# Value products in 2-byte types, with the third part of the values as a 64-column stationary tile

### What does this kernel compute?

```python
k = keys @ Wk.T + bk;        gk = key_grid @ Wgk.T + bgk
v = values @ Wv.T + bv;      gv = key_grid @ Wgv.T + bgv
# k, gk and v, gv joined along the keys: 256 + 256 = 512 keys; 16 heads of 64
att = jnp.einsum('bhqd,bhdk->bhqk', q, k_new) * scale
att_k = jnp.where(attention_mask, -jnp.inf, att[..., :nk])
att = jax.nn.softmax(jnp.concatenate([att_k, att[..., nk:]], axis=-1), axis=-1)
out = jnp.einsum('bhqk,bhkd->bhqd', att, v_new)      # the value products
x = x + (out @ Wo.T + bo)
x = x + ffn(layernorm(x))
```

### What does the change do?

The values are kept as three bf16 parts instead of two fp32r parts. ScalarE makes the first, GpSimd subtracts it from the value, makes the second, and subtracts again for the third. The turned fp16 probabilities go into the products as they are; the widening is gone, and the factor 1 / P_SCALE moves to the sum of the two halves. A head has twelve matmuls: for each of four key tiles the first two value parts (128 columns) times the high probabilities, the third value part (64 columns) times the high probabilities, and the first two value parts times the low probabilities. The buffers of the fp16 probabilities, turned and not turned, hold two pairs of heads in place of one. The order of work on all engines and the assignment of the PSUM banks are laid out anew.

```diff
-TURNING = 2 * QT
+TURNING = 4 * QT
...
-        v_hl = sb("v_hl", [P, 2, KT, GH, 2 * DK], F32R)
+        v_parts = sb("v_parts", [P, 2, KT, GH, 4 * DK], BF16)
...
-        pt = sb("pt", [P, 2, 2, KT, S], F32R)
...
-        pt16 = sb("pt16", [P, TURNING, 2 * KT, P], F16)
+        pt16 = sb("pt16", [P, 2, QT, 2, 2, KT, P], F16)
...
+            def kv_hi_of(c, kind, n):
...
+                else:
+                    v = v_source(c, kind, n)
+                    pool.wait_ge(v_first_done, c.through((kind, n), V_KINDS))
+                    nc.gpsimd.tensor_tensor(v, v, v_columns(kind, n, 0), ALU.subtract).then_inc(kv_hi_part, 1)
+
+            def v_second(c, kind, n):
+                if (kind, n) in c.chunks:
+                    wait_apart(pool, "pool", kv_hi_part, c.through((kind, n), KV))
+                    nc.gpsimd.tensor_scalar(v_columns(kind, n, 1), v_source(c, kind, n), 1.0, 0.0,
+                                            ALU.mult, ALU.add).then_inc(v_second_done, 1)
...
+                else:
+                    pool.wait_ge(v_second_done, c.through((kind, n), V_KINDS))
+                    nc.gpsimd.tensor_tensor(v_columns(kind, n, 2), v_source(c, kind, n), v_columns(kind, n, 1),
+                                            ALU.subtract).then_inc(kv_ready, 1)
-
-            def convs(c, h, t):
-                if c.has_head(h) and widener(h, t) == "pool":
...
-                for by in ("pool", "act"):
-                    if by in (widener(h, 0), widener(h, 1)):
-                        pe.wait_ge(conv_done[by], c.widened(by, h, QT - 1))
...
+                for t in range(QT):
+                    pe.wait_ge(p16_turned[slot(h, t)], c.turned(h) + 16)
+                n_done = 0
                 for kt in range(KT):
-                    for part in range(2):
-                        last = mm(ps_o[:, h % 2, 0:S], v_hl[:, n % 2, kt, i, :], pt[:, h % 2, part, kt, :],
-                                  start=(kt == 0 and part == 0), stop=(kt == KT - 1 and part == 1))
+                    for v_cols, part in ((slice(0, P), 0), (slice(P, P + DK), 0), (slice(0, P), 1)):
+                        n_done += 1
+                        rows = slice(0, v_cols.stop - v_cols.start)
+                        last = mm(ps_o[rows, h % 2, 0:S], v_parts[:, n % 2, kt, i, v_cols],
+                                  pt16[:, h // 2 % 2, :, h % 2, part, kt, :],
+                                  start=(n_done == 1), stop=(n_done == 3 * KT))
...
-                    nc.scalar.copy(o_lo[:, h % 2, :], ps_o[DK:P, h % 2, 0:S]).then_inc(olo_done[h % 2], 1)
-
-            def convs(c, h, t):
-                if c.has_head(h) and widener(h, t) == "act":
...
+                    nc.scalar.activation(o_lo[:, h % 2, :], ps_o[DK:P, h % 2, 0:S], ACT.Copy,
+                                         scale=1.0 / P_SCALE).then_inc(olo_done[h % 2], 1)
+
+            def v_first(c, kind, n):
+                if (kind, n) in c.chunks:
+                    act.wait_ge(chunk_free[BANK[kind, n]], c.through((kind, n)))
+                    nc.scalar.copy(v_columns(kind, n, 0), v_source(c, kind, n)).then_inc(v_first_done, 1)
...
-                    V.tensor_tensor(dst, ps_o[0:DK, e, 0:S], o_lo[:, e, :], ALU.add).then_inc(o_done[e], 1)
+                    V.scalar_tensor_tensor(out=dst, in0=ps_o[0:DK, e, 0:S], scalar=1.0 / P_SCALE,
+                                           in1=o_lo[:, e, :], op0=ALU.mult, op1=ALU.add).then_inc(o_done[e], 1)
```

More of the change, by code:

```diff
@@ L184, in tile, with turned @@
         return 2 * QT * self.pair(h) + 2 * t + h % 2
-    def widened(self, engine, h, t):
-        tiles = WIDENED[engine]
-        return len(tiles) * (self.b + h // H) + sum(tile <= (h % H, t) for tile in tiles)
+    def turned(self, h):
+        return 16 * (H // 4 * self.b + h // 4)
     def has_head(self, h):
@@ L286, in xattn_ffn_kernel @@
         lo16_done = sem("lo16_done")
-        conv_done = {e: sem(f"conv_done_{e}") for e in ("act", "pool")}
+        v_zeros = sem("v_zeros")
+        v_first_done = sem("v_first_done")
+        v_second_done = sem("v_second_done")
         first_moved = sem("first_moved")
@@ L391, in slot, with v_columns, v_source @@
         def slot(h, t):
[L393 to L398, removed]
+            return h // 2 % 2 * 2 * QT + 2 * t + h % 2
+        def v_columns(kind, n, part):
+            i = int(kind[1])
+            v = v_parts[:, n % 2, 2 * i:2 * i + 2, :, :].rearrange("p k h d -> p (k h) d")
+            return v[:, :, part * DK:(part + 1) * DK]
+        def v_source(c, kind, n):
+            return kv_out[:, c.turn((kind, n)), :].rearrange("p (k d) -> p k d", d=DK)
         def some(value):
@@ L478, in turns @@
                     return
-                if some(c.head(h) - 1):
-                    by = widener(h - 2, t)
-                    wait_apart(sp, "sp", conv_done[by], c.widened(by, h - 2, t))
+                if some(c.pair(h) - 1):
+                    wait_apart(sp, "sp", o_full[h % 2], c.pair(h) - 1)
                 wait_apart(sp, "sp", lo16_done, c.tile(h, t) + 1)
-                sp.dma_start_transpose(pt16[:, slot(h, t), :, :],
+                sp.dma_start_transpose(pt16[:, h // 2 % 2, t, h % 2, :, :, :].rearrange("p a k s -> p (a k) s"),
                                        p16[:, slot(h, t), :, :].rearrange("p a k -> p (a k)")
@@ L525, in _ @@
             load_weight("gk", 2)
-            turns(f, 2, 0)
-            load_mask(f, 3)
-            turns(f, 3, 0)
+            turns(p, 17, 1)
+            load_x(f)
+            turns(p, 18, 0)
             weight_split("v", 0)
@@ L531, in _ @@
             load_weight("v", 2)
-            turns(f, 2, 1)
+            turns(p, 19, 0)
+            load_mask(p, 11)
+            turns(p, 18, 1)
             weight_split("k", 2)
             load_weight("gv", 2)
-            load_ctx(f)
-            turns(f, 3, 1)
+            turns(p, 19, 1)
             turns(f, 4, 0)
-            load_x(f)
             turns(f, 5, 0)
+            load_mask(p, 12)
             turns(f, 4, 1)
-            load_mask(f, 4)
+            turns(f, 5, 1)
             load_mask(f, 5)
-            turns(f, 5, 1)
             turns(f, 6, 0)
             turns(f, 7, 0)
+            load_ctx(f)
+            load_mask(f, 6)
             turns(f, 6, 1)
@@ L571, in _ @@
             turns(f, 16, 0)
+            load_mask(f, 10)
             turns(f, 17, 0)
-            load_mask(f, 10)
             turns(f, 16, 1)
-            def batch(c):
[L577 to L582, removed]
+            turns(f, 17, 1)
+            turns(f, 18, 0)
+            turns(f, 19, 0)
+            load_mask(f, 11)
+            load_mask(f, 12)
+            turns(f, 18, 1)
+            turns(f, 19, 1)
+            def batch(c):
+                load_x(c)
                 turns(c, 4, 0)
+                load_mask(c, 5)
                 turns(c, 5, 0)
                 turns(c, 4, 1)
-                load_mask(c, 4)
                 turns(c, 5, 1)
-                load_mask(c, 5)
+                load_side(c)
                 turns(c, 6, 0)
-                load_x(c)
                 turns(c, 7, 0)
                 turns(c, 6, 1)
+                load_mask(c, 6)
+                turn_quantised(c)
                 turns(c, 7, 1)
-                load_mask(c, 6)
                 turns(c, 8, 0)
+                load_ctx(c)
                 turns(c, 9, 0)
-                load_side(c)
+                load_mask(c, 7)
                 turns(c, 8, 1)
                 turns(c, 9, 1)
-                load_mask(c, 7)
                 turns(c, 10, 0)
@@ L618, in batch @@
                 turns(c, 17, 0)
+                load_mask(c, 10)
+                turns(c, 16, 1)
+                turns(c, 17, 1)
+                load_mask(c, 11)
                 store(c)
-                turns(c, 16, 1)
-                load_mask(c, 10)
+                turns(c, 18, 0)
+                turns(c, 19, 0)
+                turns(c, 18, 1)
+                load_mask(c, 12)
+                turns(c, 19, 1)
             with sp.Fori(1, B - 1) as b:
@@ L990, in scores @@
                 needed = [("q", n), ("k0", n)] if a == 0 else [("k1", n)]
+                banks = [SCORE_BANK[h % H // 2, t, e] for e in range(2)]
+                waited = [bank for bank, users in zip(banks, after) for user in users
+                          if user is None or isinstance(user[0], str)]
                 if t == 0:
@@ L994, in scores @@
                         if ready[0] == "q":
-                            pe.wait_ge(chunk_free[BANK[ready]], through(ready))
+                            if BANK[ready] not in waited:
+                                pe.wait_ge(chunk_free[BANK[ready]], through(ready))
                         else:
                             pe.wait_ge(kv_ready, through(ready, KV))
-                banks = [SCORE_BANK[h % H // 2, t, e] for e in range(2)]
```

(329 more changed lines are left out.)

563 lines of the change are left out of this document (229 added, 334 removed), and 18 rows, old and new, of tables (BANK, SCORE_BANK).

### Where does the old version spend its time?

One profiled execution on the slowest core, in us unless ns is written; L12 is line 12 of the kernel. 1 busy time (PEld: TensorE's weight loads), 2 busy tenths in 40 slices (PEclk: granted clock), 3 DMA queues, 4 the chain that ended last, 5 costly groups with the idle time before them and its releaser, 6 DMA issues.

```text
span 2555.2 us, 66293 instructions
## 1 busy us (share of the span) xinstructions
PE 2264.4 (89%) x16128; PEld 1929.4 (76%) x16128; DVE 2233.1 (87%) x5280; ACT 2399.7 (94%) x5456; POOL 1935.6 (76%) x2050
## 2 busy tenths in 40 slices
PE   5798988989998899988989888999989899988995
PEld 5677877777777777777778777787777787777774
DVE  7889888989888998888988889888889888898886
ACT  6999999999999999999999999999999999999995
POOL 4687777877778877778877778777788777787774
PEclk8999999999999999999999999999999999999998
DMA  6776666676666666666666666766666666667674
GB/s 177 137 136 137 134 139 138 138 142 134 136 135 138 138 140 133 138 133 141 134 137 133 140 139 133 143 129 138 132 142 135 139 134 134 137 132 143 131 128 89
DMA packets 1178192, 347.95 MB, mean 136 GB/s; under 512 B 1106992, under 2 KB 1176624, under 8 KB 1178160
## 3 DMA queue, kind: packets, MB, share of 16 engines
q1 hardware_dynamic: 1178160, 347.59, 67.2%
HBM read 66.40 MB, written 8.39 MB: 29 GB/s over the span
## 4 chain that ended last, share of the span: by engine, by line
PE 35%; ACT 19%; issue 15%; DVE 14%; DMA 9%; SPq 8%; ACTq 1%; DVEq 0%; POOL 0%; POOLq 0%
PE ps_work L893 11%; PE ps_work L977 9%; PE ps_work L1009 7%; PE ps_o L1026 7%; ACT ps_work L1208 7%; DMA pt<-p 5%; SPq L483 5%; DVE p L1681 4%; ACT p L1225 4%; DVE ps_work L1666 4%; DMA x_sb<-x_dram 3%; ACT pt L1241 3%; ACT kv_out L1193 2%; SPq L434 2%; DVE kv_out L1592 1%
## 5 line engine op out<-in xcount | busy, mean ns | idle before, releaser
L713 POOL TENSOR_SCALAR pt<-pt 128x1024 fp32r<-128x1024 f16 x512 | 547.4, 1069 | 344.3 <-DMA pt<-p 305.1
L1681 DVE SCALAR_TENSOR_TENSOR p<-ps_work,recips,p 128x512 f16<-128x512 f32 x1024 | 750.5, 743 | 39.6 <-ACT p L1225 37.9
L1225 ACT ACTIVATE p<-ps_work,recips 128x512 f16<-128x512 f32 x1024 | 671.5, 686 | 41.9 <-DVE recips L1674 28.1
L1208 ACT ACTIVATE ps_work<-ps_work,neg_max 128x512 f32<-128x512 f32 x1024 | 678.7, 664 | 25.9 <-DVE neg_max L1666 17.3
L1666 DVE CUSTOM_DVE_ANT_1 ps_work<-ps_work,mask_sb 128x512 f32<-128x512 f32 x896 | 605.7, 702 | 61.9 <-PE ps_work L1009 53.2
L1026 PE MATMUL ps_o<-pt,v_hl 128*128 128x256 f32 x4096 | 592.8, 291 | 66.9 <-ACT pt L1241 30.9
L1026 PEld LDWEIGHTS ps_o<-pt,v_hl 128*128 128x128 f32 x4096 | 528.1, 193 | 127.7 <-issue 110.7
L1241 ACT ACTIVATE pt<-pt 128x1024 fp32r<-128x1024 f16 x512 | 538.3, 1061 | 25.4 <-DMA pt<-p 17.4
L1009 PE MATMUL ps_work<-k_hi,q_hi 64*128 64x512 f32 x1024 | 257.3, 498 | 143.3 <-DVE p L1681 122.6
L705 POOL TENSOR_TENSOR k_lo<-kv_out,k_hi 128x512 fp32r<-128x512 f32 x256 | 339.0, 1324 | 16.1
L705 POOL TENSOR_TENSOR v_hl<-kv_out,v_hl 128x512 fp32r<-128x512 f32 x256 | 329.7, 1288 | 15.7
(11 more groups left out here) (120 smaller groups left out, 5613.2 us busy)
## 6 DMA issues: line engine op xcount, KB each, us to landing
mask_sb<-mask_dram SPq DMA_DIRECT2D x256, 128.0 KB, 2.5
pt<-p SPq DMA_TRANSPOSE x1024, 3.1
x_sb<-x_dram SPq DMA_DIRECT2D x32, 256.0 KB, 3.0
side_raw<-side_t_dram SPq DMA_DIRECT2D x32, 256.0 KB, 3.0
scr_b<-ctx_t_dram SPq DMA_DIRECT2D x32, 256.0 KB, 3.1
out_dram<-y SPq DMA_DIRECT2D x31, 256.0 KB, 2.3
wo_sb<-wo_t_dram SPq DMA_DIRECT2D x1, 1024.0 KB, 6.2
z<-xq SPq DMA_TRANSPOSE x64, 2.4
```

The costliest lines, as they stand in the source:

```text
L713: nc.gpsimd.tensor_scalar(dst, src, 1.0 / P_SCALE, 1.0, ALU.mult, ALU.mult).then_inc(conv_done["pool"], 1)
L1208: nc.scalar.activation(s, s, ACT.Exp, bias=neg_max[:, h % HEADS, t:t + 1], scale=-1.0, accum_out=sums[:, h % HEADS, t:t + 1]).then_inc(exp ...
L1225: nc.scalar.activation(p16[:, slot(h, t), 0, :], ps_work[:, SCORE_BANK[h % H // 2, t, h % 2], :], ACT.Copy, scale=recips[:, h % HEADS, t:t ...
L1681: V.scalar_tensor_tensor(out=p16[:, slot(h, t), 1, :], in0=ps_work[:, SCORE_BANK[h % H // 2, t, h % 2], :], scalar=recips[:, h % HEADS, t: ...
```

### What were the times without the change?

| quantity | value |
|---|---|
| time, median of three | 2559.98 us (2559.11 to 2560.72) |
| the profiled execution: its time and its span | 2556.95 us, 2555.2 us |
| TensorE matmuls busy | 2264.4 us, 89% |
| TensorE weight loads busy | 1929.4 us, 76% |
| VectorE busy | 2233.1 us, 87% |
| ScalarE busy | 2399.7 us, 94% |
| GpSimd busy | 1935.6 us, 76% |
| mean granted TensorE clock | 0.981 of full speed |
| transposing DMAs of the probabilities | 1024, median 3.1 us to landing |

### Faster or slower?

New time over old: 1.1033, so slower.

The changed kernel takes 2823.96 us (median of four runs, 2822.84 to 2828.76) against 2560.35 us before in the same comparison. The ratio is 1.1033, with a 95% interval of 1.1014 to 1.1052: it is about 10% slower.

The account below looks back on a forecast made before the run. TensorE was to set the end, over 95% busy: 2,264 + 260 + 410 = 2,934 us, lowered to a forecast of 2,870 us for group tails and the faster 2-byte pace; range 2,540 to 3,040 us.

Parts of the forecast that it names:

- ScalarE and GpSimd are relieved: Without 512 widening copies on each, ScalarE (94% before) and GpSimd fall well under 85%; of no use, as it lies beside the path.
- The change of shape at 0.10 us: TensorE's value products: eight changes between 128-column and 64-column tiles a head, 0.8 us a head, about 410 us in all.
- The four more products a head: TensorE's value products: twelve a head at the old 0.126 us apiece, 0.50 us more a head, about 260 us in all.
- the faster pace: 2-byte value products on TensorE may run nearer the 2.4 GHz column rate, saving at most a third of the 260 us.
- The sum: TensorE's work after the change: 2,264 us busy before, plus 260 us and 410 us, makes 2,934 us.
- the tails of groups: TensorE: the sum counts tails of groups that run together when the engine has less idle time; no size given.
- The other side: A change of columns costs nothing visible: TensorE needs some 2,264 + 200 us, kernel near 2,490 us; chance of faster 0.24.

### Why was the prediction right?

**Main cause.** The kernel became slower because each 64-column product stands between two products on the full array, and TensorE loses 0.11 us whenever the shape of its array changes: eight times a head, 4,096 times in all. With the same twelve products and the third part loaded as 128 columns, 64 of them zeros, the kernel took 2496.93 us instead of 2823.96 us, and was 2.5% faster than the one before. The products were busy for 1196.5, 853.8 and 742.0 us with eight changes a head, with two (the four 64-column products in a row, one run, 2525.31 us) and with none (full tiles), which is 0.11 us a change at either step. The Trainium skill states ("TensorEngine Tiling (Array Packing)", section Key Properties): "Changing tiling mode (not just tile) drains the TensorE." The runs agree that it is the change that costs, and not the narrow tile; that the lost time is a drain is the page's reading, as no row of the trace names it.

**ScalarE and GpSimd are relieved, and here it is of no use.** The prediction said that without the widening both fall well under 85% and that this lies beside the path. ScalarE fell from 94% to 74%, GpSimd from 76% to 58%, and TensorE went from 89% to 98% busy, with 92% of the chain of waits. This step held. ScalarE's busy time fell by 299.8 us. Its own rows would give 380.6 us (538.3 us of widening less 157.7 us for the first value part), but its instructions overlap less than before.

**What made the padded kernel faster than the one before is not separated.** With the third part loaded as 128 columns TensorE has 93.4 us more to do than in the kernel before (2357.8 against 2264.4 us) and waits less (135.8 against 290.8 us idle); its mean granted clock is 0.993 instead of 0.981. The change also brought deeper buffers and a new order of work, and no run takes these apart from the relief of ScalarE and GpSimd.

**The change of shape at 0.10 us.** The prediction read one late start of 0.10 us, from the score products on half the rows to the value products, and took it for columns as well: 410 us. Measured were 454.5 us, 0.111 us a change. The mechanism was right and the size nearly so. Nothing in the trace of before showed a change of columns, though, and the price came from a single pair of lines: that it came out so close is in part luck.

**The four more products a head.** This term was mis-sized: 260 us were forecast, from a pace of 0.126 us apiece as before. In a head's group of twelve on full tiles, 1.48 us with a last product of 0.27 us, the 2-byte products run at (1.48 - 0.27) / 11 = 0.110 us. All of them on the full array are busy for 742.0 us, only 149.2 us more than the eight fp32r ones a head at 592.8 us. The forecast allowed the faster pace at most a third off this term, and it was 43%. The slip is in the sum: 256 columns at 2.4 GHz are 0.107 us, and so much less than 0.126 us on each of 6,144 products is about 120 us, 46% of 260, since the eight products that were there before run faster too.

**The sum.** 592.8 + 149.2 + 454.5 is 1196.5 us for the value products. The rest of TensorE's busy time fell by 96.1 us (from 1671.6 to 1575.5 us). Two things make up most of it. The prediction named the first, without a number: the tails of groups. TensorE's busy time lay in 436 separate stretches before and in 43 after, as counted in the traces, and each ends in a tail of about 0.16 us (a matmul of 0.28 us less the pace of 0.12 us), which is some 63 us. It did not name the second, the clock: the mean granted share was 0.981 before and 0.993 after. Of TensorE's busy time 79.5 us lay at the lower of the two levels (1.2 and 2.4 GHz) before and 17.2 us after. The projections' products start 0.213 us apart there and 0.119 us apart at the higher level, so some 27 us went with it, an estimate. Before the stretch at the lower level that began at 1023.0 us in the kernel before, TensorE had paused twice for 0.9 us, on VectorE and ScalarE. TensorE ended at 2772.0 us instead of the 2,934 us of the sum, and the time at 2824 us instead of 2,870 us. The pace and the rest were less than was summed, by 111 and 96 us, and the changes of shape 44 us more; part of the difference the forecast had taken off by feel.

**The other side.** The prediction gave about 2,490 us for a kernel in which a change of columns costs nothing. The kernel with the third part on the full array is that case, and took 2497 us. That the numbers meet is luck: the prediction gave TensorE some 2,464 us of work there and next to no idle time, and the trace has 2357.8 us of work and 135.8 us idle, with TensorE at only 30% of the chain. Against the changed kernel its busy time fell by 414.2 us and the time by 327 us, since the idle time grew from 49.1 to 135.8 us. VectorE was at 89%, and 28% of the chain was its own: once TensorE has room, the waits between the engines count as well. They showed again when the third part was left out: the kernel took 2518.03 us in its one run, although TensorE had 173.9 us less to do than with full tiles.

**A rival that fell.** One might blame the narrow weight load. The Trainium skill states ("TensorEngine Tiling (Array Packing)", section Restrictions and Gotchas) that column tiling excludes Fast Weight Load. The traces agree so far as 64-column loads took 110 ns, and 128-column loads 98 ns. But with all twelve products narrow (one run, which leaves out the second value part) the loads stayed behind the matmuls: 746.1 us busy against 742.0 us. The load is dearer, and that is not where the time went.

### What carries over to other kernels?

Half the columns are not half the time: a narrow stationary tile between full ones costs two changes of the array's shape, here 0.22 us, and saves nothing. With the same 256 moving columns, twelve narrow products took as long as twelve full ones. Fill the tile with zeros to the full width (2497 us here), or put tiles of one shape in a row (2525 us, one run); the twelve products of one head differed by 0.9 us between the worst order and the full tiles. And before taking work from the busiest engine, see what the change gives to the next one: TensorE had 291 us of idle time in 2555 us, and the change gave it 508 us more to do.

### What did the runs show of the hardware that was not expected?

A change of shape shows in no wait of the matmuls: TensorE counts as busy. Only the row of the weight loads has it, as gaps on both sides of each 64-column load, 0.21 us ahead of it (0.12 us at the head's first) and 0.12 us behind it. The part put down to "issue" ahead of the value products' loads came to 419.7 us in the changed kernel and to 66.1 us with full tiles. Mixed products of a bf16 stationary tile and fp16 moving columns kept a pace of 0.110 us for 256 columns, where the fp32r value products had 0.127 us (2.18 us for sixteen, less the 0.28 us of one, over 15).
